# Order of the last two quarters at the end, and values rounds split in halves around the second batch's row maxima

## What was changed

The end: on VectorE `normalise1(3)` comes ahead of `margins(2)`, the residual and norm of quarter 3 come ahead of `margins(2)` and `choose_one(2)`, and `finish(2)` comes after `choose_one(3)`. On ScalarE `zt_copy(3, 3)` comes ahead of `gated_down_copy(2)`. On TensorE `gated_down_rows(2)` and `last_product(2)` come after `base_product(3)`, with 2 and 6 clock matmuls, and the 8 ahead of `out1_proj(3)` become 10. The front: `values` is split into `weighted_values` and `sums`, the halves stand between other pairs of `nat_second`, and the calls of `values(0, 2)`, `out_proj` and `scores(1, ...)` are in another order.

```diff
 ScalarE, end
             low_rank_exp(2)
+            zt_copy(3, 3)
             gated_down_copy(2)
-            zt_copy(3, 3)
             low_rank_exp(3)
 VectorE, end
             project(2)
+            normalise1(3)
             match(2)
-            margins(2)
-            normalise1(3)
-            choose_one(2)
             residual1(3)
             norm_stats(3, 3)
-            finish(2)
+            margins(2)
             norm_apply(3, 3)
+            choose_one(2)
             project(3)
             match(3)
             margins(3)
             choose_one(3)
+            finish(2)
             finish(3)
 TensorE, front
-            def values(b, j):
+            def weighted_values(b, j):
                 pe.wait_ge(exp_ok, UH * b + 2 * j + 2)
...
+                for g in range(G0):
+                    nc.tensor.matmul(PS[VS * g:VS * (g + 1), 6, :], V2[:, b, j, g, :], PT[:, 2 * j + g // 2, g % 2, :], ...)
+            def sums(b, j):
+                for g in range(G0):
+                    last = nc.tensor.matmul(PS[VS * g:VS * (g + 1), 7, :], C0s[... "vmask" ...], PT[:, 2 * j + g // 2, g % 2, :], ...)
                 last.then_inc(pv_ok, 1)
+            def values(b, j):
+                weighted_values(b, j)
+                sums(b, j)
...
             nat_second(5)
-            values(0, 0)
+            weighted_values(0, 0)
             nat_second(6)
             nat_second(7)
-            scores(0, 4)
+            sums(0, 0)
             nat_second(8)
             nat_second(9)
-            scores(0, 5)
+            scores(0, 4)
             nat_second(10)
             nat_second(11)
-            values(0, 1)
+            scores(0, 5)
             for n in range(12, 16):
                 nat_second(n)
+            weighted_values(0, 1)
             max_rows(1)
-            values(0, 2)
+            sums(0, 1)
             scores(1, 0)
             scores(1, 1)
-            out_proj(0)
+            values(0, 2)
             scores(1, 2)
             scores(1, 3)
+            scores(1, 4)
+            out_proj(0)
+            scores(1, 5)
             values(1, 0)
-            scores(1, 4)
             out_proj(1)
-            scores(1, 5)
             transposes(1, 0)
             values(1, 1)
 TensorE, end
-            keep_clock(8)
+            keep_clock(10)
             out1_proj(3)
-            gated_down_rows(2)
-            last_product(2)
             keep_clock(10)
             transposes(3, 3)
             keep_clock(2)
             projections(3)
             base_product(3)
+            gated_down_rows(2)
+            keep_clock(2, 1)
+            last_product(2)
+            keep_clock(6, 1)
             gated_down_rows(3)
             last_product(3)
```

More of the change, by code:

```diff
@@ L1037, in values @@
                         pe.wait_ge(ont_ok, 2)
[L1038 to L1042, removed]
+                for g in range(G0):
+                    nc.tensor.matmul(PS[VS * g:VS * (g + 1), 6, :], V2[:, b, j, g, :], PT[:, 2 * j + g // 2, g % 2, :],
+                                     start=(j == 0), stop=(j == NB - 1))
+            def sums(b, j):
+                for g in range(G0):
+                    last = nc.tensor.matmul(PS[VS * g:VS * (g + 1), 7, :], C0s[0:BK, C0["vmask"].start + j * VS:C0["vmask"].start + (j + 1) * VS],
+                                            PT[:, 2 * j + g // 2, g % 2, :], start=(j == 0), stop=(j == NB - 1))
                 last.then_inc(pv_ok, 1)
+            def values(b, j):
+                weighted_values(b, j)
+                sums(b, j)
             def out_proj(q):
@@ L1257, in last_product, with keep_clock @@
                 last.then_inc(f_ps, 1)
-            def keep_clock(n):
+            def keep_clock(n, bank=4):
                 for _ in range(n):
-                    nc.tensor.matmul(PS[:, 4, :], identr[:, :], W1hi[:, 0, :], start=True, stop=True)
+                    nc.tensor.matmul(PS[:, bank, :], identr[:, :], W1hi[:, 0, :], start=True, stop=True)
             up(0)
```

## The program it belongs to

```python
x = x + L0_xattn(layernorm(x), ctx)          # 16 heads of 8, 77 keys, softmax
x = x + L0_ffn(layernorm(x))                 # 8 experts of 512, silu, top 2
x = x + L1_xattn(layernorm(x), ctx, mask)    # rmsnorm, rope, 4 heads of 32, softmax
x = x + L1_ffn(layernorm(x))                 # x @ W.T plus a gated low-rank part:
#   proj = l2norm(x @ Wp.T + bp);  logits = proj @ l2norm(sim) * scale
#   lw = softmax(logits); only the top one of 4 is kept: ret
#   out = x @ W.T + sum_i ret_i * (x @ Wd_i.T) @ Wu_i.T     (ranks 1, 2, 4, 8)
```

## Baseline

| | before |
|---|---|
| time, median of 3 runs | 224.59 us |
| the profiled execution, its own time | 224.2 us |
| its span in the profile | 222.4 us |
| PE busy | 203.8 us (92%) |
| PEld busy | 167.3 us (75%) |
| DVE (VectorE) busy | 133.4 us (60%) |
| ACT (ScalarE) busy | 88.2 us (40%) |
| POOL (GpSimd) busy | 51.5 us (23%) |
| mean granted TensorE clock | 0.968 |
| chain that ended last | PE 78%, DVE 12%, ACT 4%, issue 3% |

### Its profile

The page is one execution under the profiler, slowest core; times in us unless marked ns, Lnnn a source line. Parts: engine busy times, 40 slices in busy tenths (PEclk is TensorE's granted clock), DMA queues, the critical chain, the costliest instruction groups (busy, mean ns, idle before and its releaser), DMA issues.

```text
span 222.4 us, 3837 instructions
## 1 busy us (share of the span) xinstructions
PE 203.8 (92%) x1453; PEld 167.3 (75%) x1453; DVE 133.4 (60%) x422; ACT 88.2 (40%) x149; POOL 51.5 (23%) x57
## 2 busy tenths in 40 slices
PE   7989998979999999999989999979999989995942
PEld 5746633335899999998988998978998977662731
DVE  2798566586989887545317446514725725869151
ACT  2276745268335234432763422852333370141010
POOL 2255992016932025300000201200201201110110
PEclk9999999699999999999999999999999999998596
DMA  6994032000000000000000000000000000000000
GB/s 189 395 391 187 4 94 94 0 3 0 0 4 0 0 4 1 3 0 0 3 0 0 3 0 3 1 0 27 0 1 3 0 0 27 0 0 1 24 0 24
DMA packets 4989, 8.27 MB, mean 37 GB/s; under 512 B 414, under 2 KB 3179, under 8 KB 4715
## 3 DMA queue, kind: packets, MB, share of 16 engines
q1 hardware_dynamic: 4394, 7.33, 9.2%
q10 hardware_dynamic: 576, 0.71, 1.0%
HBM read 7.51 MB, written 0.52 MB: 36 GB/s over the span
## 4 chain that ended last, share of the span: by engine, by line
PE 78%; DVE 12%; ACT 4%; issue 3%; POOL 1%; POOLq 0%; ACTq 0%; DVEq 0%
PE PS L1182 23%; PE PS L1167 7%; PE PS L1168 6%; PE PS L1171 6%; PE PS L1041 6%; PE PS L1261 3%; PE PS L954 3%; PE PS L990 2%; PE PS L1027 2%; PE PS L1214 2%; PE PS L1256 2%; DVE rsum L588 2%; PE PS L962 2%; DVE PTs L766 2%; ACT L413 1%
## 5 line engine op out<-in xcount | busy, mean ns | idle before, releaser
L1182 PE MATMUL PS<-W2s,H 128*128 128x128 f32 x512 | 68.4, 277 | 0.0
L396 ACT ACTIVATE H<-PS 128x512 f32<-128x512 f32 x64 | 38.0, 597 | 74.0 <-PE PS L1171 73.6
L1182 PEld LDWEIGHTS PS<-W2s,H 128*128 128x128 f32 x512 | 62.5, 192 | 1.7 <-ACT H L396 0.8
L1167 PE MATMUL PS<-Zhi,W1hi 128*128 128x256 f32 x128 | 41.2, 322 | 1.0 <-ACT H L396 1.0
L1171 PE MATMUL PS<-Zlo,W1hi 128*128 128x256 f32 x128 | 36.1, 282 | 0.0
L1168 PE MATMUL PS<-Zhi,W1lo 128*128 128x256 f32 x128 | 36.0, 281 | 0.0
L235 POOL TENSOR_TENSOR rstd<-ve,mhalf 128x2 f32<-128x2 f32 x12 | 8.4, 697 | 101.9 <-DVE ve L499 101.9
L737 DVE SCALAR_TENSOR_TENSOR X<-PS,gate,X 128x128 f32<-128x128 f32 x64 | 19.4, 344 | 15.5 <-PE PS L1182 15.3
L1167 PEld LDWEIGHTS PS<-Zhi,W1hi 128*128 128x128 f32 x128 | 24.4, 191 | 2.2 <-issue 2.2
L1168 PEld LDWEIGHTS PS<-Zhi,W1lo 128*128 128x128 f32 x128 | 24.4, 190 | 0.0
L1171 PEld LDWEIGHTS PS<-Zlo,W1hi 128*128 128x128 f32 x128 | 24.1, 188 | 0.0
(11 more groups left out here) (166 smaller groups left out, 304.7 us busy)
## 6 DMA issues: line engine op xcount, KB each, us to landing
Wst<-up SPq DMA_DIRECT2D x8, 256.0 KB, 5.4
W2s<-down SPq DMA_DIRECT2D x2, 1024.0 KB, 11.5
C1s<-c SPq DMA_DIRECT2D x1, 749.0 KB, 7.8
W1s<-w SPq DMA_DIRECT2D x1, 581.0 KB, 9.0
X<-x SPq DMA_DIRECT2D x2, 256.0 KB, 4.4
out<-X SPq DMA_DIRECT2D x4, 128.0 KB, 1.8
C0s<-c ACTq DMA_DIRECT2D x1, 356.0 KB, 6.5
ctx<-ctx SPq DMA_DIRECT2D x1, 308.0 KB, 6.7
```

The source lines that it names most:

```text
L396: nc.scalar.activation(H[:, u % NH, :], PS[:, u % 2, :], ACT.Silu).then_inc(silu_ok, 1)
L1167: nc.tensor.matmul(to, hi, Zhi[:, columns_of(q)], start=(i == 0), stop=False)
L1182: last = nc.tensor.matmul(PS[:, 2 + n % NY, t * P:(t + 1) * P], H[:, u % NH, i * SQ + t * P:i * SQ + (t + 1) * P], W2s[:, e, 2 * pair + i, :],
```

## Timing with the edit

The edit saved 3.5% of the run time.

| | before | after |
|---|---|---|
| time, median | 224.37 us (223.28 to 225.16, 4 runs) | 216.31 us (215.99 to 216.78, 4 runs) |
| ratio to before, 95% interval | | 0.9646, [0.9599, 0.9692] |
| the profiled execution, its own time | 224.2 us | 216.55 us |
| its span | 222.4 us | 214.7 us |
| mean granted TensorE clock | 0.968 | 1.00 |

The kernel is 8.06 us faster by the medians; in the two profiled executions the last residual add starts 7.76 us earlier, and the spans differ by 7.7. Three lines of the page after: TensorE's busy time and its share in 40 slices of the span, and the granted clock.

A forecast was written before the change was run, and what follows sets the result against it. The prediction took the end as bound by the latency of quarter 3's chain, with quarter 2's low-rank part in its way. Sum: 224.6 - 6.0 (end) - 0.8 (front) + 0.2 (stores) = 218.0 us, range 216.5 to 220.4.

The forecast's parts named there:

- the place of quarter 3's softmax division in VectorE's list: End, VectorE: quarter 2's choice no longer precedes the division; its reciprocal starts about 0.7 us earlier, the residual add 1.3.
- Two costs that the sum held: End: clock matmuls may hold the last transposes for 0.2 us; two stores that now follow closely add 0.2 us.
- The last products at full speed: End: the clock matmuls left in the wait should bring the last products to full speed, worth 0.5 us.
- The residual add: End, quarter 3: starts about 1.3 us earlier than 204.37 us, since quarter 2's choice no longer precedes it.
- The division: End, quarter 3's softmax: its reciprocal starts about 0.7 us earlier than 200.71 us.
- The transposes: End, quarter 3: estimated at 206.1 us, 5.8 us earlier, with the ten clock matmuls at full speed hidden.
- Quarter 2's choice: End: its 1.6 us fits into the wait for quarter 3's projections.
- The clock matmuls: End: those left in the wait for quarter 3's choice may hold the last transposes for 0.2 us.
- The two stores that now follow closely: End of the kernel: added 0.2 us to the forecast time.
- The front: Ahead of the expert loop: halves hide most VectorE idling, TensorE is freer; 0.8 us, which the loop hands on.
- The rival of the prediction: Front: new waits drop the clock to half into the expert loop, about 226 us; chance of slower 0.03.

## Afterwards

### Why the prediction of 218.0 us was wrong, and where

The prediction was 218.0 us with a range of 216.5 to 220.4; the measured time is 216.31 us, 8.06 us under before, where 6.6 were forecast. The direction was as forecast, and so was most of the mechanism at the end. The step that failed first is the place of quarter 3's softmax division in VectorE's list, which made the residual add come 1.7 us earlier where 1.3 were forecast. Two costs that the sum held, 0.2 us each, did not come either, and for the front the clock was left out.

In what follows the end is the stretch from the last silu of the expert loop to the last residual add, and the front that from the first reduction of the second batch's row maxima to the first silu.

The main cause of the measured outcome is the end. Before, quarter 3's transposes stood on TensorE behind quarter 2's low-rank products and ten clock matmuls, both at half clock. On VectorE quarter 3's softmax division stood behind two steps of quarter 2 (`match` and `margins`), and its residual and norm behind quarter 2's choice as well. The end took 41.2 us before and 34.5 after: 6.7 us of the 7.76 by which the last residual add comes earlier in the two traces. With the new end and the old front the end takes the same 34.5 us; that kernel as a whole took 219.45 us, 4.8 under before, with a slower front in its trace (27.4 us for 26.3).

What that is made of, told by the time from the last silu to quarter 3's transposes, which was 33.4 us before:
- Clock: with the order untouched and eight more clock matmuls that close TensorE's gaps ahead of quarter 2's products, the clock stayed full until quarter 3's transposes. They came after 30.5 us, and the end took 38.4, 2.8 less than before.
- TensorE's order: with it (and ScalarE's, which goes with it) new, and VectorE's old, they came after 28.8 us, another 1.7. With the old order at full clock they stood 1.4 us behind the ready rows (211.02 against 209.64 us), held by the ten clock matmuls of 2.58 us. No run leaves these ten out of the old order, so how much of the 1.7 us that alone would give is not shown.
- VectorE's order: with it new as well they came after 27.1 us, another 1.7. The kernel with VectorE's old order, save that `finish(2)` stayed last, took 218.15 us, 1.8 more than the changed one. (Its end took 2.7 us more in the trace, where the clock fell once more.)
- The last products at full speed give the other 0.5 us. Without the ten clock matmuls that the change adds the kernel took 216.66 us, and its end 0.7 us more in the trace. By the medians they are worth 0.35 us, which is within the spread of the executions. The new order keeps the clock up to the transposes without them.

Point by point:
- The residual add was to come about 1.3 us earlier. It was 1.7: 201.62 us, or 202.66 with the 1.04 us by which the loop ends earlier added back, against 204.37. The division was to start 0.7 us earlier and started 1.1 earlier (198.53 us, or 199.57 with the same added, against 200.71). The forecast 0.7 us is what the rows of before give for a place ahead of `margins(2)` alone. The change puts the division ahead of `match(2)` too (so the diff; the text above it names only `margins(2)`), and the two operations of `match(2)`, 0.42 us each, then ran while TensorE did quarter 3's projection, at no cost. This is the step that failed first, a misread place in the order.
- The transposes were to come 5.8 us earlier. It was 6.3 us, for that reason. From the start of the residual add to the transposes it took 2.96 us, where about 3 were forecast, and the ten clock matmuls, at full speed 2.55 us, did hide in it.
- Quarter 2's choice was to fit into the wait for quarter 3's projections. It does: it ends at 206.05, and the first operation on the projections starts at 206.19.
- The clock matmuls were to hold the last transposes for 0.2 us. They did not; they ended at 210.26 and the transposes started at 210.39, 0.06 us behind the choice.
- The two stores that now follow closely were to cost 0.2 us. From the start of the last add to the end of the span it is 2.67 us in both traces, so they cost nothing.
- The last products at full speed were to give 0.5 us. They took 0.71 us for 1.22, and from the transposes to the last add it is 7.4 us for 7.9.
- The front was to give 0.8 us. The idle times of VectorE shrank as forecast (1.71 and 1.69 to 0.85 and 0.62 us), the row maxima ended 1.7 us earlier (1.8 forecast), the division behind them started 0.5 us earlier (0.4 forecast), and the loop 1.04 us earlier. The second batch's reductions had started 0.23 us later, so the front itself is 1.3 us shorter.

That the front's number came near was in part luck, because it rests on one execution of a front whose clock falls. The old front ran at half clock for 3.4, 6.8 and 10.2 us in three executions, and took 26.3, 27.4 and 28.3 us. With the new front it was at full clock in every trace and took 25.0 us or less. With the new end in both, the old front took 219.45 us and the new one 216.31, 3.1 us less; with the old end in both, the difference was 1.6 us. The prediction spoke of the clock in the front only as a danger of the new order; it is the old one that fell. The line through the three old executions, an estimate, puts an old front without loss of clock at about 25.4 us, so by it the larger part of what the new front gives is clock. No run kept the clock in the old front, so this split is not shown. The halves around the row maxima are what brings the gain: with them and the old order behind them the front kept its clock and took 24.2 us, and the kernel took 215.76 us. That is 0.55 us under the changed kernel, which was timed apart, so the later part of the new order gives nothing and rather costs.

So the forecast gain of 6.6 us is short of 8.06 by 1.46: 0.7 us in the end, 0.24 ahead of the loop, 0.2 in the stores, and 0.3 by which the medians differ more than the two profiled executions. The 0.7 in the end are 0.45 from the division's place and 0.2 from the hold that did not come, against a forecast of 5.8 - 0.2 + 0.5, taken as 6. Another 0.22 us of the missed time is that the median of before came out at 224.37 us with a fourth execution and not at 224.59.

The rival of the prediction, a clock that falls in the new front and costs more than the end gives, did not come: the granted clock of the changed kernel is 1.00.

In these traces VectorE took its list in the written order. Before, quarter 3's projection was done at 203.68 us, and the residual add that reads it started at 204.37, right behind the last operation of quarter 2's choice. The Trainium skill, "TensorE: Matmul & The Clock Gate", section "Architectural detail: the array is 16× 32×32, not 1× 128×128", calls the queues of ScalarE and VectorE strict FIFO; the trace agrees, with these two times.

### What to carry to other kernels

Where a last chain of latencies ends a kernel, write on every engine first what that chain needs and put the other work into its waits; each engine's list counts by itself: here the end shrank from 41.2 to 37.2 us by TensorE's new order and clock matmuls, and to 34.5 by VectorE's new order on top (about 1 us of that last step is a fall of the clock in the one trace). Read a moved line against its new neighbours on both sides before you sum: one place mistaken cost a forecast 0.4 us. And look at the granted clock of every thin stretch in more than one execution: a stretch that falls to half there is both a cost to be gained and a reason why one trace misstates it.

### What the runs showed of the hardware

The clock fell without any long stop. In the kernel before it fell at about 40.8 us. From 38 to 40 us TensorE was busy for 0.94 us of 2, with no single wait over 1.1 us, as this window of it shows (stretch, its us, busy by engine, PEclk):

```profile
38.00:40.00 2.00, 0.94 (x5) 0.67 (x5) 1.28 (x4) 0.00 (x0) 0.00 (x0) 1.00 0.00 0
```

The same window of the changed kernel, where it stayed at full speed:

```profile
38.00:40.00 2.00, 2.00 (x15) 0.75 (x14) 1.38 (x2) 1.17 (x2) 0.00 (x0) 1.00 0.00 0
```

A wait alone did not decide it. The changed kernel kept full speed over a wait of 1.04 us that ended at 47.01. The kernel before kept it through a wait of 3.75 us at the end and fell only at about 218.3:

```profile
217.64 0.39 PE L1242 MATMUL PS<-C0s,dn 128*32 128x128 f32 x2 [3.75 <-DVE dn L815]
```

Once fallen to 1.2 GHz (0.50) it stayed there for 3.4, 6.8 and 10.2 us in three executions of the same front, although TensorE was then busy nearly throughout. In the longest, with more clock matmuls at the end, TensorE was busy for all 5 us from 40 to 45, and the clock rose only at about 49.9. The times of the kernel before spread too, from 222.31 to 225.43 us in one set of seven, its mean clock from 0.983 down to 0.953. The Trainium skill, "TensorE: Matmul & The Clock Gate", section "What's actually happening", says that the throttled state is the default and that activity releases it, and that the monitor is not reset when a kernel starts, so that the moment of a transition varies. The traces agree as to the moment: in two executions that ran this stretch alike up to then (the wait of 1.06 us ended at 39.43 us in both) the clock fell at 40.8 us in one and at 39.7 in the other. What decides in a given execution how long it stays down, no run here shows.
